# Bfloat16 token lists in two expert layers, and a dense feed-forward from products of rounded parts

**Profiler page.** One profiled execution on the slowest core, in us unless ns is written; L12 is line 12 of the kernel. 1 busy time (PEld: TensorE's weight loads), 2 busy tenths in 40 slices (PEclk: granted clock), 3 DMA queues, 4 the chain that ended last, 5 costly groups with the idle time before them and its releaser, 6 DMA issues. The chain is left out here.

```text
span 1478.0 us, 20486 instructions
## 1 busy us (share of the span) xinstructions
PE 1126.5 (76%) x7566; PEld 741.6 (50%) x7566; DVE 869.1 (59%) x1694; ACT 529.5 (36%) x940; POOL 188.4 (13%) x147
## 2 busy tenths in 40 slices
PE   6888864899177758902889999869976896469997
PEld 5445543565134335501445565645543454369996
DVE  4667766264646554777286556530077786647774
ACT  0654322233137644675134334332135330213332
POOL 0000000475010000000000011100000000026662
PEclk9799785799589869955989999879978888569998
DMA  6000009122300000000000000010000000335552
GB/s 204 1 2 1 2 16 384 52 82 64 86 1 2 2 1 0 1 0 0 16 1 1 1 1 1 1 57 23 0 1 1 1 2 2 100 100 149 149 152 50
DMA packets 21842, 63.08 MB, mean 43 GB/s; under 512 B 3816, under 2 KB 14151, under 8 KB 19024
## 3 DMA queue, kind: packets, MB, share of 16 engines
q1 hardware_dynamic: 13248, 44.33, 9.1%
q0 software_dynamic: 7584, 12.99, 3.7%
q10 hardware_dynamic: 912, 4.45, 0.9%
HBM read 51.22 MB, written 11.98 MB: 43 GB/s over the span
## 5 line engine op out<-in xcount | busy, mean ns | idle before, releaser
L2713 PE MATMUL ps<-gate_act,downT 128*128 128x384 f32 x96 | 33.0, 508 | 65.5 <-DVE gate_act L2883 65.5
L1045 PE MATMUL ps<-wide,stat 64*96 64x384 f32 x256 | 67.2, 606 | 12.6 <-ACT wide L1271 10.0
L342 PE MATMUL ps<-con,xn 96*128 96x96 f32 x192 | 32.6, 369 | 57.8 <-DVE xn L411 57.8
L2535 ACT ACTIVATE gelu_out<-ps 128x768 f32<-128x768 f32 x32 | 26.1, 815 | 138.2 <-PE ps L257 127.8
L262 ACT ACT_TABLE_LOAD x31 | 39.8, 1283 | 96.5 <-PEq L982 56.9
L2603 POOL DMA_INDIRECT yT<-rows,row_source x24 | 39.4, 1642 | 259.0 <-DVEq L1940 206.9
L2705 PE MATMUL ps<-xT,yT 128*128 128x384 f32 x192 | 63.7, 495 | 4.9 <-DVE xT L2808 4.9
L584 PE MATMUL ps<-late_w,xT 128*96 128x512 f32 x128 | 60.2, 610 | 7.1 <-DVEq L666 7.1
L1153 DVE RECIPROCAL recip<-ps 128x96 f32<-128x96 f32 x64 | 48.1, 751 | 29.6 <-PE ps L1072 27.2
L2403 POOL DMA_INDIRECT xT<-rows,source x31 | 33.5, 1080 | 232.6 <-DVEq L2369 222.0
L1072 PE MATMUL ps<-weights,vals 96*32 96x96 f32 x1024 | 38.4, 273 | 29.0 <-DVE oT L1155 29.0
(11 more groups left out here) (380 smaller groups left out, 2843.4 us busy)
## 6 DMA issues: line engine op xcount, KB each, us to landing
w_raw<-in_moe SPq DMA_DIRECT2D x16, 1024.0 KB, 5.3
expert_raw<-in_moe SPq DMA_DIRECT2D x8, 768.0 KB, 7.9
late_w<-in_att SPq DMA_DIRECT2D x1, 3072.0 KB, 26.2
rows_back<-made SPq DMA_DIRECT2D x8, 384.0 KB, 8.3
raw_w<-in_raw SPq DMA_DIRECT2D x1, 2304.0 KB, 17.0
expert_w<-in_moe SPq DMA_DIRECT2D x1, 2048.0 KB, 8.0
patches<-in_patches ACTq DMA_DIRECT2D x2, 768.0 KB, 8.8
patches<-in_patches SPq DMA_DIRECT2D x2, 768.0 KB, 16.6
```

The costliest lines, as they stand in the source:

```text
L342: last = nc.tensor.transpose(forth[i % RING][:, m, :], xn[:, i % XN, m * P:(m + 1) * P], ident[0:SEQ, 0:SEQ])
L1045: last = nc.tensor.matmul(scores[u % 2][0:R, b, :, :], stat[half, c % 2, m, image(u)], wide[half, c % 2, m, :, image(u)], start=True, stop ...
L2713: last = nc.tensor.matmul(ps[:, 2 * c + m, 0:CT], downT[:, k, m * P:(m + 1) * P], gate[:, k, c * CT:(c + 1) * CT], start=k == 0, stop=k == ...
```

**Timings so far.**

- time, median of 3 runs: 1479.9 us (1478.56 to 1484.21)
- the profiled execution's own time: 1479.86 us
- its span in the profile: 1478.0 us
- TensorE matmul busy: 1126.5 us (76%)
- VectorE busy: 869.1 us (59%)
- ScalarE busy: 529.5 us (36%)
- GpSimd busy: 188.4 us (13%)
- mean granted clock of TensorE: 0.845 of full

**Computes.**

```python
def _L0_ffn_ref(x, ...):            # 8 experts, two for each token
    topk_weights, topk_indices = top_k(x_flat @ router_w + router_b, k=2)
    topk_weights = softmax(topk_weights)
    ...                             # sort the (token, expert) pairs by expert, run each expert on its
                                    # tokens, add the rows back to their tokens times topk_weights

def _L2_ffn_ref(x, Wr, W1, b1, W2, b2):
    probs = softmax(xf @ Wr.T)      # the last of 8 experts alone, on all tokens
    h = gelu(xf @ W1[7] + b1[7])    # 256 -> 1024
    y = (h @ W2[7] + b2[7]) * probs[:, 7:8]    # 1024 -> 256

def _L3_ffn_ref(x, w_router, w1, w2, bias):
    expert_weights, top_experts = top_k(softmax(xf @ w_router), 2)
    ...                             # as in layer 0, with at most 384 tokens for each expert
    return out + bias
```

**Change tried.** The lists' matrices become bfloat16, with the token number cut into two parts (a multiple of 64 and a rest) and the share into three bfloat16 parts. The numbers get a product of their own, and the list of rows is released after it; the shares follow in a second set of 32 products. Layer 3's bias sum is cut into two halves, one ahead of the router's logits and one behind the shares. Layer 2's feed-forward splits its weights, its inputs and its hidden numbers into high and low parts and makes each product out of three; the second products of a chunk now follow its own first products, and the router's choices are done after the first chunk's hidden part. The constant `place` is stored as two.

```diff
@@ router (layer 3; layer 0 has the same in sparse_experts)
-        told = spare[:, NA:3 * NA].rearrange("p (k i v t) -> p k i v t", k=2, i=IMAGES, v=2)
+        told = spare[:, NA:3 * NA].rearrange("p (v k i t) -> p v k i t", v=2, k=2, i=IMAGES)
+        told_share = spare[:, 3 * NA:6 * NA].rearrange("p (v k i t) -> p v k i t", v=3, k=2, i=IMAGES)
...
-                last = nc.tensor.matmul(list_ps, in_lane[:, k, i, :], told[:, k, i, :, :].rearrange("p v t -> p (v t)"),
-                                        start=n == 0, stop=n == 2 * IMAGES - 1)
+                last = nc.tensor.matmul(list_ps, in_lane[:, k, i, :], told[:, :, k, i, :], start=n == 0, stop=n == 2 * IMAGES - 1)
             last.then_inc(S.list_made.sem, 1)
+            pe.wait_ge(S.lane_ready.sem, S.lane_ready.value(0, 5))
+            for n in range(2 * IMAGES):
+                k, i = divmod(n, IMAGES)
+                last = nc.tensor.matmul(share_ps, in_lane[:, k, i, :], told_share[:, :, k, i, :], start=n == 0,
+                                        stop=n == 2 * IMAGES - 1)
+            last.then_inc(S.list_made.sem, 1)
...
+        if layer == 3:
+            nc.vector.tensor_copy(lane_row, col(core, "lane", SEQ))
+            final_bias(0)
...
+            nc.vector.tensor_copy(lane_half, lane[:, :, :])
+            for v, name in enumerate(("place_high", "place_low")):
+                token = col(core, name, SEQ)[:, 0:IMAGES]
+                nc.vector.tensor_tensor(told[:, v], in_tile, token.unsqueeze(1).unsqueeze(3).broadcast_to(wide), ALU.mult)
...
-                nc.vector.tensor_tensor(in_lane[:, k, i:i + PART, :], core.con[0:SEQ, lanes:lanes + P].unsqueeze(1).broadcast_to(part),
-                                        lane[:, k, i:i + PART].unsqueeze(2).broadcast_to(part), ALU.is_equal)
+                nc.vector.tensor_tensor(in_lane[:, k, i:i + PART, :], lane_row.unsqueeze(1).broadcast_to(part),
+                                        lane_half[:, k, i:i + PART].unsqueeze(2).broadcast_to(part), ALU.is_equal)
...
-            nc.vector.tensor_tensor(S.h[:, :, :], S.h[:, :, :], row(core, "b3", SEQ).unsqueeze(1).broadcast_to([SEQ, IMAGES, D]),
-                                    ALU.add).then_inc(S.h_ready.sem, 1)
+            three_parts(nc, dve, top[:, 0:2, :], top[:, 2:4, :], share_parts)
 
             dve.wait_ge(S.list_made.sem, S.list_made.value(0, 1))
-            nc.vector.tensor_copy(listed[:, :, :], list_ps.rearrange("p (v t) -> p v t", v=2))
+            nc.vector.tensor_copy(listed[:, 1, :], list_ps[:, 0])
+            dve.drain()
+            nc.vector.tensor_tensor(listed[:, 0, :], list_ps[:, 1], listed[:, 1, :], ALU.add)
...
             dve.sem_inc(S.list_ready.sem, 1)
+            for v in range(3):
+                nc.vector.tensor_tensor(told_share[:, v], in_tile, share_parts[:, v].unsqueeze(3).broadcast_to(wide), ALU.mult)
...
@@ gelu_expert (layer 2)
+    w1_parts = sb("w1_halves2", [P, 2, DK, HIDDEN], F32R)
+    w2_parts = sb("w2_halves2", [P, 2, HK, D], F32R)
+    x_parts = sb("x_halves2", [P, 2, DK, CT], F32R)
+    act_out = sb("gelu_out2", [P, 2, 2, CT])
+    hid = sb("hidden_halves2", [P, 2, HK, CT], F32R)
...
-                            last = nc.tensor.matmul(ps[:, 2 * (n % 2) + w, 0:CT], w1[:, k, at:at + P], S.xT[:, k, tokens(t)],
-                                                    start=k == 0, stop=k == DK - 1)
+                            last = product(nc, ps[:, 2 * (n % 2) + w, 0:CT], (w1_parts[:, 0, k, at:at + P], w1_parts[:, 1, k, at:at + P]),
+                                           (x_parts[:, 0, k, :], x_parts[:, 1, k, :]), k == 0, k == DK - 1)
...
+                        if m == 0 and k % 2 == 0:
+                            pe.wait_ge(S.hid_ready.sem, S.hid_ready.value(0, t * JOBS + k // 2 + 1))
+                            if t == 0:
+                                pe.wait_ge(S.w2_split.sem, S.w2_split.value(0, k // 2 + 1))
+                        last = product(nc, ps[:, 4 + 2 * (t % 2) + m, 0:CT], (w2_parts[:, 0, k, cols], w2_parts[:, 1, k, cols]),
+                                       (hid[:, 0, k, :], hid[:, 1, k, :]), k == 0, k == HK - 1)
...
-            logits_of(pe)
-            pe.wait_ge(S.w_in[0].sem, S.w_in[0].value(0, 16))
-            for t in range(CHUNKS + 1):
-                if t < CHUNKS:
-                    hidden(t)
-                if t == 0:
-                    turned_shares(pe)
+            flat_logits(pe)
+            hidden(0)
+            turned_logits(pe)
+            down(0)
+            turned_shares(pe)
+            for t in range(1, CHUNKS):
+                hidden(t)
+                if t == 1:
                     pe.wait_ge(S.rank_ready.sem, S.rank_ready.value(0, 2))
-                if t >= 1:
-                    down(t - 1)
+                down(t)
...
+            def split_hidden(t):
+                for j in range(JOBS):
+                    n = t * JOBS + j
+                    dve.wait_ge(S.gelu_ready.sem, S.gelu_ready.value(0, n + 1))
+                    if j == 0 and t >= 1:
+                        dve.wait_ge(S.out_ready.sem, S.out_ready.value(0, t))
+                    part = hid[:, :, 2 * j:2 * j + 2, :]
+                    nc.vector.tensor_copy(part[:, 0], act_out[:, n % 2])
+                    dve.drain()
+                    nc.vector.tensor_tensor(part[:, 1], act_out[:, n % 2], part[:, 0].bitcast(F32), ALU.subtract
+                                            ).then_inc(S.hid_ready.sem, 1)
+                    if t == 0:
+                        low_w2(j)
...
             prepare(dve)
-            choices(dve)
...
+            low_x(0)
+            for j in range(JOBS):
+                low_w1(j)
+            split_hidden(0)
+            low_x(1)
+            choices(dve)
+            for t in range(1, CHUNKS):
+                split_hidden(t)
+                outputs(t - 1)
+                if t + 1 < CHUNKS:
+                    low_x(t + 1)
+            outputs(CHUNKS - 1)
...
@@ capacity_experts (layer 3)
             choices(dve)
             split_weights(0, 0)
+            listed_shares(dve)
             turn_rows(0)
```

More of the change, by code:

```diff
@@ L67 @@
 NOWHERE = 65536.0
+PLACE_STEP = 64
 def _columns(parts):
@@ L249, in row, with halves_of, three_parts @@
     return core.rows[0:rows, at:at + n]
+def halves_of(tensor, columns):
+    return tensor.bitcast(BF16)[:, 0:columns]
+def three_parts(nc, dve, whole, rest, parts):
+    for n in range(3):
+        nc.vector.tensor_copy(parts[:, n], whole if n == 0 else rest)
+        dve.drain()
+        if n < 2:
+            nc.vector.tensor_tensor(rest, whole if n == 0 else rest, parts[:, n], ALU.subtract)
+            dve.drain()
 def product(nc, out, lhs, rhs, start, stop):
@@ L1778, in router @@
     ps = core.ps
-    banks = (6, 4) if layer != 3 else (0, 2)
+    banks = (6, 6) if layer != 3 else (0, 2)
     flat_ps, logits_ps = ps[:, banks[0], 0:CT], ps[0:SEQ, banks[0] + 1, :]
@@ L1835, in prepare, with final_bias @@
         nc.vector.tensor_copy(rpad[:, :, 0:EXPERTS], weight(core, f"r{layer}", DK)).then_inc(S.bias_ready.sem, 1)
+        if layer == 3:
+            nc.vector.tensor_copy(lane_row, col(core, "lane", SEQ))
+            final_bias(0)
+    def final_bias(half):
+        part = slice(half * IMAGES // 2, (half + 1) * IMAGES // 2)
+        return nc.vector.tensor_tensor(S.h[:, part, :], S.h[:, part, :],
+                                       row(core, "b3", SEQ).unsqueeze(1).broadcast_to([SEQ, IMAGES // 2, D]), ALU.add)
     def choices(dve):
@@ L1948, in choices, with listed_shares @@
         dve.sem_inc(S.rank_ready.sem, 1)
+    def listed_shares(dve):
+        dve.wait_ge(S.list_made.sem, S.list_made.value(0, 2))
+        nc.vector.tensor_copy(listed[:, 1, :], share_ps[:, 0])
+        for v in (1, 2):
+            dve.drain()
+            nc.vector.tensor_tensor(listed[:, 1, :], share_ps[:, v], listed[:, 1, :], ALU.add)
+        dve.drain()
+        final_bias(1).then_inc(S.h_ready.sem, 1)
     def exponents(act):
@@ L1968, in end @@
         else:
[L1969 to L1970 removed]
+            S.lane_ready.close(5)
+            S.list_made.close(2)
             S.list_ready.close(1)
@@ L1973, in end @@
         S.routed.close(1)
-    return prepare, logits_of, turned_shares, choices, exponents, shares_out, end
+    return prepare, (flat_logits, turned_logits) if layer == 2 else logits_of, turned_shares, choices, exponents, listed_shares if layer == 3 else shares_out, end
 def gelu_expert(nc, core, ctx, weights, scratch):
@@ L1993, in gelu_expert @@
     ps = core.ps
-    for s in (S.slot_ready, S.hid_ready, S.out_ready, S.part_made, S.w_in[0], S.w_in[1]):
+    for s in (S.slot_ready, S.hid_ready, S.gelu_ready, S.out_ready, S.part_made, S.w_in[0], S.w_in[1], S.x_ready, S.w1_split,
+              S.w2_split):
+        s.turns(0)
+    w1_high, w2_high, x_high, x_split = S.moved, S.scale_ready, S.all_ready, S.x_ready
+    for s in (w1_high, w2_high, x_high):
         s.turns(0)
```

(131 more changed lines are left out.)

63 lines of the change are left out of this document (44 added, 19 removed).

**Forecast.** All three places lie on the chain: VectorE and GpSimd wait for the lists, TensorE runs without gaps through layer 2's feed-forward. Lists 16 us plus layer 2's net 7 make 23 us less, 1457 us, range 1444 to 1468.

**Outcome.** The kernel now needs 1.5% less time.

The kernel after the change takes 1457.55 us (median of 4 runs, 1456.08 to 1467.08) against 1480.91 us before (1478.56 to 1484.21): the ratio is 0.9847, with a 95% interval from 0.980 to 0.989, so 23 us less, and between 16 and 29 us less. The profiled execution has a span of 1454.3 us, 23.7 us shorter than before.

The account below looks back on a forecast made before the run.

Parts of the forecast that it names:

- The lists: Layers 0 and 3: bfloat16 products end about 1 us behind the last matrix, small steps cost 1.5 us; about 8 us less each.
- Bfloat16 on VectorE: The low end of the range, 1444 us, holds a VectorE that writes bfloat16 matrices faster.
- The shares hide behind the gather: Layers 0 and 3: share products and bias halves should hide behind the gather, some 9 us long in layer 3.
- Layer 2's products: Layer 2's feed-forward: three rounded products take 0.52 us against 645 ns; over 128 products 66 against 82.6 us, 16 us less.
- The first chunk's loss: Layer 2's first chunk: some 6 us of TensorE idle behind VectorE's splits and logits copy, plus 2 to 3 us for half clock.
- The way to end slower: Layer 2: waits in each chunk keep TensorE at half clock, 123 us for 384 matmuls, about 1504 us; slower given 0.03.

**Why the prediction came out right, and where a term was off.**

The kernel became 23 us faster (1480.91 to 1457.55 us) for two reasons. In layers 0 and 3 TensorE no longer holds up the list from which the rows are gathered, because the products that make it are bfloat16 instead of float32, and in layer 3 also because the bias sum no longer stands in front of it: 15.1 us (6.8 and 8.3). In layer 2's feed-forward three float32r products are faster than one float32 product: 16.8 us, of which 7.4 us are lost again to the new order and its splits, so 9.3 us remain. The forecast was 16 and 7, 1457 us in sum. That the sum met the median within a microsecond is partly luck: one term was 2 us too small, another 1 us too large, and repeated runs of the kernel before alone spread from 1472.9 to 1488.6 us.

**The lists.** The forecast was that VectorE's waits of about 9.8 us for the float32 list would shrink to TensorE ending about 1 us behind the last matrix, less some 1.5 us of added small steps: 8 us in each layer. It held, though the three terms one after another leave 7.3 us and not 8: TensorE's last products end 0.7 us behind VectorE's last lane matrix in layer 0, while VectorE is busy for 1.3 us with the small steps of the share, so only the steps count. The row numbers come 7.95 us sooner in layer 0 and 8.12 us sooner in layer 3. It is the data type that does it: with float32 products cut into a set of numbers and a set of shares, half the columns in each, a set still took 13.85 us (13.89 us for both at once before), and both layers became slower, by 6.8 and 3.3 us. A float32 instruction of these lists takes 0.217 us for 24 columns as for 48, two of them to a product; a bfloat16 product takes 0.06 to 0.09 us for 48 to 96 columns, all at the half clock (granted 0.50). Putting the numbers first pays only once the products are short: with numbers and shares in one bfloat16 set the list came 4.8 us later in layer 0 and 3.8 us in layer 3, of which 3.5 and 2.7 us are VectorE writing the share matrices first. In layer 3 the type is not all of it: VectorE's bias sum took 4.42 us between the matrices and the list, and then 5.45 us were idle. Had the sum stayed there, at most the idle part could have been won (an estimate from these two lengths); a run of bfloat16 lists with the bias sum in its old place was not made.

**Bfloat16 on VectorE.** The low end of the range allowed for a VectorE that writes bfloat16 matrices faster. Here it doesn't: two quarters of the lane matrix take 2.56 us in bfloat16, and three took 3.90 us in float32, 1.28 against 1.30 us each. The Trainium skill, "VectorE: DVE Perf Modes", section "What auto-detection actually checks", has the engine take its doubled rate for two sources where every tensor is 16-bit with a step of plus or minus one; the trace agrees, as here the second source is one number repeated over 128 columns, and the time did not move.

**The shares hide behind the gather.** Right in layer 3, where they are done 4.5 us before the rows land. Not quite in layer 0, and this is the step of the lists that failed: the row numbers come 7.95 us sooner but the first hidden row only 6.81 us. TensorE's 32 share products end just where the transposes of the first tile of rows begin, but the products of the expert also stand behind the second tile's transposes, and these still waited 0.20 us for their gather: they start 5.68 us after the first gather was issued, 4.92 us before the change. That is 0.76 of the 1.14 us lost; the rest lies behind these transposes. GpSimd shows a difference here: its first two gather instructions took 1.43 and 1.78 us, mostly while VectorE was writing the share matrices, against 1.22 and 1.03 us before, with VectorE idle. Where both the second set and that writing are gone from behind the list, with numbers and shares in one bfloat16 set, the gathers took 1.22 and 1.03 us again and 0.7 us of the stretch came back. TensorE's products do not slow the gathers: with a second set of float32 products running they took 1.22 and 1.03 us too. That VectorE's writing slows them was not tried alone. The sum of both layers is 15.1 us instead of 16.

**Layer 2's products.** The forecast took the spacing of 0.17 us from layer 3's experts and set 66 us against 82.6 us, 16 us less. Its 10.3 us for sixteen float32 products is the time from one set's first instruction to the next one's (1032.14 to 1042.46 us); the set's own length in the trace is 10.48 us. Putting float32 products back into the new order made the stage 16.8 us longer. The Trainium skill, "FP8 and Floating Point Precision", section "TensorE Precision Notes", says that a true float32 product takes four passes through the array; the trace comes near that, with 645 ns for a float32 product of 384 columns against 172 ns for one float32r product, 3.7 times as much.

**The first chunk's loss** is the term that was mis-sized. The forecast was 6 us of TensorE idle while VectorE splits the hidden part and then copies the logits, and 2 to 3 us of half clock, 9 us in all. The wait was where it was said, ended by that copy, but 4.8 us long, and the products behind it ran for about 3 us at a granted clock of 0.50, twice as slow as at full clock, which costs half of that time. Moving the copy in front of the splits took the wait and the half clock away and made the stage 6.2 us shorter (1452.13 us for the whole kernel, 0.9798 of before, 0.976 to 0.984). All that order and splits cost is 7.4 us, so layer 2 brought 9.3 us instead of 7.

**The way to end slower**, a TensorE that stays at the half clock through layer 2 because each chunk waits, did not come: from the second chunk on TensorE has no gap, and the granted clock is 1.00 over 50 us.

**What to carry to other kernels.**

Before cutting columns from many small float32 products, see whether their time depends on the columns at all: here it didn't, and the type of the operands (in layer 3 with the bias sum moved out of the way) was worth 8 us in each list where an order of numbers first was worth nothing without it. Where a stage is rebuilt so that another engine feeds TensorE, look for the first chunk's small copies behind long splits: one 0.55 us copy in the wrong place cost 6.2 us, 4.8 in the wait and most of the rest in the clock behind it. And when work moves to another place, check which transfer it was holding back: with numbers and shares in one set the store of the stream came out among the gathers, and in the one trace of it the rows needed 6.7 us more.

**What the runs showed of the hardware that was not expected.**

A gather of 384 rows from HBM by GpSimd's indirect DMA came in late where a large store was issued amid it: with the 1.5 MB store issued 6.2 us after the first gather the rows were there 15.3 us after it, and with the store issued 9.0 us after it, when they had landed, 8.6 us. In the changed kernel the store misses the gather by 0.4 us (transposes start at 1289.44, the store is issued at 1289.86). Before the change the store was issued 7.2 us ahead of the gather and took 7.7 us to land, and the rows needed 8.75 us, though a 1 MB weight load was issued 2.9 us after the first gather. This is one trace of each.

GpSimd's gather instructions themselves took longer where VectorE was at work on large tensors: the third one in layer 3 took 1.00 us before the change, with VectorE idle, 2.82 us in the changed kernel and 3.02 us with numbers and shares in one set, with VectorE splitting weights or adding the bias. The cause was not tried alone.

TensorE's clock was granted at 0.97 through most of a 4.8 us pause and at 0.50 for the 2.9 us of work behind it: the price of the pause was paid after it, by products that had nothing to wait for.
